# Re-ordered opening, split clearing of a staging buffer, and a new order in linear attention

**Trace summary.** One profiled execution on the slowest core, in us unless ns is written; L12 is line 12 of the kernel. 1 busy time (PEld: TensorE's weight loads), 2 busy tenths in 40 slices (PEclk: granted clock), 3 DMA queues, 4 the chain that ended last, 5 costly groups with the idle time before them and its releaser, 6 DMA issues.

```text
span 199.8 us, 4225 instructions; the slowest of 8 cores (196.2 to 199.8 us)
## 1 busy us (share of the span) xinstructions
PE 187.0 (94%) x1448; PEld 152.4 (76%) x1448; DVE 133.9 (67%) x419; ACT 107.5 (54%) x202; POOL 67.6 (34%) x114
## 2 busy tenths in 40 slices
PE   7299999999999599999999999999999999989995
PEld 2169997688688488879988889787877767757784
DVE  1616166569676987698348796969889968118860
ACT  2145487775468224433211428295697877984450
POOL 4634954654889931022222407220000000001410
PEclk9755999999999999999999999999999999999999
DMA  4599500000000000379399200000000000000000
GB/s 61 161 267 300 195 2 2 2 0 3 0 26 3 0 2 2 95 209 209 85 206 223 43 0 3 0 0 5 0 2 3 0 3 3 0 3 0 0 5 26
DMA packets 5246, 10.73 MB, mean 54 GB/s; under 512 B 709, under 2 KB 1607, under 8 KB 5098
## 3 DMA queue, kind: packets, MB, share of 16 engines
q1 hardware_dynamic: 5076, 10.46, 20.8%
q10 hardware_dynamic: 150, 0.01, 0.1%
HBM read 10.27 MB, written 0.20 MB: 52 GB/s over the span
## 4 chain that ended last, share of the span: by engine, by line
PE 81%; DVE 8%; POOL 4%; DMA 3%; issue 2%; ACT 1%; SPq 0%; DVEq 0%; ACTq 0%; POOLq 0%
PE bank L1224 11%; PE bank L1226 9%; PE bank L1225 9%; PE bank L1464 8%; PE bank L1572 6%; PE bank L1564 6%; PE bank L1511 5%; PE bank L1285 4%; DMA pool<-q_in 3%; DVE hn L875 3%; PE bank L1234 2%; PE bank L1556 2%; PE bank L1492 2%; PE bank L1545 2%; PE bank L1219 2%
## 5 line engine op out<-in xcount | busy, mean ns | idle before, releaser
L759 ACT ACTIVATE sg<-bank 128x512 f32<-128x512 f32 (+1 forms) x26 | 14.7, 580 | 21.8 <-PE bank L1226 16.4
L509 POOL TENSOR_SCALAR rtmp<-mv 128x2 f32<-128x2 f32 (+2 forms) x11 | 2.6, 239 | 68.3 <-DVE mv L865 68.1
L398 POOL TENSOR_TENSOR hbuf<-pool,gb 128x512 f32<-128x512 f32 x9 | 11.5, 1280 | 30.3 <-DMA gb<-cw_rows 13.2
L1129 DVE CUSTOM_DVE_ANT_0 hbuf<-bank,gb 128x1024 f32<-128x1024 f32 x16 | 19.0, 1222 | 3.6 <-PE bank L1564 1.8
L883 DVE TENSOR_TENSOR ul<-bank,uh 128x256 fp32r<-128x256 f32 (+2 forms) x19 | 8.5, 451 | 18.5 <-ACT uh L646 18.4
L875 DVE TENSOR_SCALAR hn<-x,mv,rs 128x128 f32<-128x128 f32 x42 | 16.2, 530 | 5.9 <-POOL rs L510 4.7
L1464 PEld LDWEIGHTS bank<-dw,hbuf 128*128 128x128 f32 x160 | 19.6, 191 | 0.8
L1464 PE MATMUL bank<-dw,hbuf 128*128 128x128 f32 x160 | 19.9, 276 | 0.0
L646 ACT ACTIVATE uh<-bank 128x256 fp32r<-128x256 f32 (+2 forms) x19 | 7.7, 410 | 20.1 <-PE bank L1234 20.0
L1285 PEld LDWEIGHTS bank<-w,hbuf 128*128 128x128 f32 x128 | 16.9, 200 | 1.6 <-issue 1.0
L1285 PE MATMUL bank<-w,hbuf 128*128 128x128 f32 x128 | 17.9, 285 | 0.2 <-ACT hbuf L684 0.2
(11 more groups left out here) (217 smaller groups left out, 478.2 us busy)
## 6 DMA issues: line engine op xcount, KB each, us to landing
gb<-cw_rows SPq DMA_DIRECT2D x20, 256.0 KB, 6.6
rope_t<-rope_in SPq DMA_DIRECT2D x1, 1024.0 KB, 12.4
gb<-gw_in SPq DMA_DIRECT2D x1, 640.0 KB, 6.8
gb<-uw_in SPq DMA_DIRECT2D x1, 640.0 KB, 9.1
dw<-dw_in SPq DMA_DIRECT2D x1, 640.0 KB, 10.1
pool<-q_in SPq DMA_DIRECT2D x2, 256.0 KB, 6.1
pool<-wa_in SPq DMA_DIRECT2D x1, 457.0 KB, 4.7
x<-x_in SPq DMA_DIRECT2D x2, 128.0 KB, 3.7
```

The lines of the kernel that those rows point to most:

```text
L1129: dve.tensor_tensor_reduce(to, psum[:, b:b + w], shade[t], 1.0, LEAST, ALU.add, ALU.max, mx[:, t, g * GH + h:g * GH + h + 1]).then_inc(a_f ...
```

**Starting point.**

- measured time, median of 3: 202.12 us (200.79 to 202.14)
- the profiled execution's own time: 201.57 us
- its span on the slowest core: 199.8 us (196.2 to 199.8 over the eight cores)
- TensorE busy: 187.0 us (94%)
- VectorE busy: 133.9 us (67%)
- ScalarE busy: 107.5 us (54%)
- GpSimd busy: 67.6 us (34%)
- mean granted TensorE clock, cores 0 to 7: 0.974 0.983 0.974 0.991 0.983 0.966 0.974 0.966

**Computes.**

```python
x = x + 0.5 * _L0_ffn_ref(_layernorm(x, axis=-1), ...)   # network, first time
x = x + _L0_attn_ref(_layernorm(x, axis=-1), ...)        # linear attention
x = x + 0.5 * _L0_ffn_ref(_layernorm(x, axis=-1), ...)   # network, second time
x = x + 0.5 * _L1_ffn_ref(_layernorm(x, axis=-1), ...)   # mixture of experts
x = x + _L1_attn_ref(_layernorm(x, axis=-1), ...)        # causal attention
x = x + 0.5 * _L1_ffn_ref(_layernorm(x, axis=-1), ...)

def _L0_ffn_ref(x, ln_gamma, ln_beta, fc1_q, fc1_scales, fc1_bias, fc2_q, fc2_scales, fc2_bias):
    ...
    h = (x - mu) * jax.lax.rsqrt(var + EPS) * ln_gamma + ln_beta
    y = jax.nn.silu(h.reshape(-1, H) @ w1 + fc1_bias)
    z = y @ w2 + fc2_bias
    return residual + 0.5 * z.reshape(residual.shape)

def _L0_attn_ref(x, Wq, Wk, Wv, Wp, bp, conv_w, conv_b):
    ...
    q = jax.nn.elu(q) + 1.0
    k = jax.nn.elu(k) + 1.0
    kv_state = jnp.einsum('bhnd,bhne->bhde', k, v)
    k_state = k.sum(axis=2)
    attn_out = jnp.einsum('bhnd,bhde->bhne', q, kv_state)
    denom = jnp.maximum(jnp.einsum('bhnd,bhd->bhn', q, k_state), 1e-06)[..., None]
    attn_out = (attn_out / denom).transpose(0, 2, 1, 3).reshape(b, s, d)
    xp = jnp.pad(x, ((0, 0), (1, 1), (0, 0)))
    local = xp[:, :-2, :] * conv_w[:, 0] + xp[:, 1:-1, :] * conv_w[:, 1] + xp[:, 2:, :] * conv_w[:, 2] + conv_b
    return (attn_out + local) @ Wp.T + bp
```

**Patch.**

- Opening: the load of the first weight is issued after the first piece of x, ahead of the second; VectorE normalizes the first half ahead of the dequantization; the moments of the second chunk stand between the splits; on TensorE the filler products are 13 and 3 in place of 12 and 2, and the bias product stands ahead of the second half's transposes.
- Clearing: the second token tile's windows of `stq` are cleared by GpSimd behind the low part of the attention weights, the first's by ScalarE at the opening (a copy of a zero, broadcast); the last 128 columns of each group of 640 are no longer cleared.
- GpSimd: the masks and ones are made ahead of the second chunk's deviation.
- ScalarE: the high part of the gate weights is copied in the first network; the residual of the second chunk is taken after the seventh Silu.
- Linear attention: transpose, state and key products of TensorE, and the copies and splits beside them, come in another order, with 2 filler products in place of 6.

```diff
@@ sync @@
             for c, (a, b) in enumerate(((0, 2), (2, CT), (CT, TB))):
                 sp.dma_start(x[:, a:b, :], xv[:, a:b, :]).then_inc(x_loaded[c], 16)
-                if c == 1:
+                if c == 0:
                     sp.dma_start(raw_q[:, 0, :], q1_in).then_inc(q_loaded, 16)
@@ gpsimd @@
-            rstd(1)
-            pool.wait_ge(hi_ready, 1)
-            pool.tensor_tensor(wl[:, :], raw_a, wh[:, :].bitcast(F32), ALU.subtract).then_inc(wl_ready, 1)
             pool.wait_ge(ident_ready, 1)
             pool.tensor_copy(identb[:, :], ident)
...
             pool.wait_ge(onesb_ready, 1)
+            rstd(1)
+            pool.wait_ge(hi_ready, 1)
+            pool.tensor_tensor(wl[:, :], raw_a, wh[:, :].bitcast(F32), ALU.subtract).then_inc(wl_ready, 1)
+            pool.memset(windows(1).bitcast(F32), 0.0).then_inc(stg_clear_too, 1)
             rstd(2)
...
             rstd(6)
-            pool.memset(stq[:, :, :].bitcast(F32), 0.0).then_inc(stg_clear, 1)
             rstd(7)
@@ windows, new @@
+        def windows(t):
+
+            return stq[:, t, :].rearrange("p (g n) -> p g n", g=G)[:, :, 0:GH * P]
@@ scalar: ffn @@
                     if n == 3:
                         ln(2 * p + 1)
+                        if p == FFN0:
+                            act.wait_ge(g_loaded, 32)
+                            act.activation(gh[:, :], raw_g, ACT.Copy).then_inc(hi_ready, 1)
+                    if n == 6:
                         residual(2 * p + 1)
@@ scalar: linear @@
                 kv_features(0)
                 kv_features(1)
+                high(3, 0)
                 q_features(0)
-                act.wait_ge(g_loaded, 32)
-                act.activation(gh[:, :], raw_g, ACT.Copy).then_inc(hi_ready, 1)
-                ln(3)
+                high(3, 1)
+                keep(3, 0)
+                keep(3, 1)
@@ scalar: opening @@
             act.activation(warm[:, :], warm[:, :], ACT.Silu)
+            act.wait_ge(still_ready, 1)
+            act.activation(windows(0), still[:, 0:1].unsqueeze(2).to_broadcast([P, G, GH * P]), ACT.Copy)\
+                .then_inc(stg_clear, 1)
@@ vector: linear @@
                 norm(3, 1)
+                split(3, 0)
                 k_map(1)
-                split(3, 0)
                 split(3, 1)
@@ vector: split_q @@
-                    dve.wait_ge(stg_clear, 1)
+                    dve.wait_ge(stg_clear_too if t else stg_clear, 1)
@@ vector: opening @@
             moments(0, 1)
+            norm(0, 0)
             dve.wait_ge(q_loaded, 16)
...
             dve.tensor_scalar(w1f, raw_q[:, 0, :], -128.0, None, ALU.add).then_inc(beta_ready, 1)
-            norm(0, 0)
             norm(0, 1)
...
             split(0, 0)
+            moments(1, 0)
             split(0, 1)
+            moments(1, 1)
             dve.wait_ge(b1_full, 1)
...
-            moments(1, 0)
-            moments(1, 1)
@@ tensor: ffn @@
                 unit(p, 1, 0)
-                if p == FFN0:
-                    biased_product()
@@ tensor: linear @@
                 q_product(0)
+                ln(3, 0)
+                state(range(0, 2))
                 take(5)
-                spin(5, 5)
-                ln(3, 0)
-                spin(5, 1)
-                state(range(0, 2))
+                spin(5, 2)
                 ln(3, 1)
+                kv_product(2)
                 state(range(2, 4))
-                kv_product(2)
                 kv_product(3)
...
-                local((2, 0), (2, 2))
+                local((2, 0))
                 turn(1)
                 project(0)
-                local((3, 0), (3, 2))
+                local((2, 2), (3, 0), (3, 2))
@@ tensor: opening @@
-            spin(0, 12)
+            spin(0, 13)
             pe.wait_ge(ident_ready, 1)
             ln(0, 0)
+            spin(4, 3)
...
                 .then_inc(scales_full, 1)
+            biased_product()
             ln(0, 1)
-            spin(4, 2)
             pe.wait_ge(w2_ready, 1)
```

More of the change, by code:

```diff
@@ L353, in macaron @@
             sem("s_full"), sem("kx_ready"), sem("o_full"), sem("yt_ready"), sem("yt_full"), sem("mix_ready"))
-        stg_clear = sem("stg_clear")
+        stg_clear, stg_clear_too = sem("stg_clear"), sem("stg_clear_too")
         rope_loaded, place_ready, end_loaded = sem("rope_loaded"), sem("place_ready"), sem("end_loaded")
```

**Estimate beforehand.** TensorE, busy for 94% of the span, was taken to set the end. Clearing 2.3, opening 1.2 and linear attention 0.5 us sum to 4.0 us, from 202.1 to 198.1 us, range 195.5 to 200.4.

**After the run.** The edit saved 2.5% of the run time.

The changed kernel takes 197.03 us (median of 5 runs, 196.17 to 197.22) where the kernel before takes 202.14 us: a ratio of 0.975, interval 0.970 to 0.979. It is faster by 5.1 us; 198.1 us had been forecast, with a range of 195.5 to 200.4 us. The profiled execution took 196.17 us, with spans of 189.9 to 194.5 us over the eight cores (196.2 to 199.8 before).

What follows compares the result with a forecast made beforehand.

Steps and rivals of the forecast that it cites:

- The clearing: Clearing of `stq` on GpSimd beside a VectorE normalization: splitting and moving it removes TensorE's 2.34 us idle, about 2.3 us gained.
- The opening: Start of the kernel up to the first network: shorter first wait and perhaps earlier clock rise, taken as 1.2 us, less sure.
- The first reason: Opening: normalizing the first half ahead of the dequantization cuts TensorE's 3.88 us wait for the first normalized tiles.
- the second half of x: Opening: it now queues behind 256 KB of weights, and VectorE takes its moments first; a counter-effect without its own size.
- the bias product: Opening: its 1.70 us only moves; with it ahead, dense products follow one another and the clock may rise earlier.
- Linear attention: Between query product and second half: transpose, state and key products replace fillers and a gate-weight copy, worth about 0.9 us.
- The late residual: Residual moved to late in the first network: delays the table load and returns about 0.4 us of linear attention's gain.

**Why the prediction was right, and where its steps missed.**

**The main cause.** The largest part of the gain is one stall taken away. The kernel before cleared 5120 elements per partition on GpSimd in one instruction of 4.37 us, and a normalization on VectorE that started 0.08 us behind it took 4.43 us in place of 0.60; TensorE stood idle 2.34 us for it. With the new clearing alone in the kernel before, it took 198.25 us beside 202.4 (ratio 0.981). That is 3.9 of the 5.5 us of device time that the whole change gave on the same chip, and 2.7 of 5.2 us in the mean core (the mean of the eight cores' spans). With only the old clearing put back into the changed kernel, it took 201.1 us, 0.994 of the time before. In the mean core the two views of the clearing do not give the same figure (2.7 us and 4.2 us), in part because the stall, while it stands, hides what the new order gains just ahead of it.

**The clearing: forecast 2.3 us, found 2.5 us in the trace, and more in the device time.** The forecast took TensorE's idle time. The distance between the transposes of the two halves, which fell from 3.6 to 1.1 us, gives 2.5.
**The opening: forecast 1.2 us, found 1.8 us in the mean core of one profile; the reasons given for it were not borne out.** The first reason was that normalizing the first half ahead of the dequantization cuts TensorE's first wait. The wait did fall, from 3.88 to 1.99 us in the slowest cores and from 2.20 to 1.28 in the mean. But with the load and the normalization put back the kernel took 198.5 us, and its mean core lost 0.5 us once each kernel is compared with the kernel before on its own chip, which these runs cannot tell from zero; its first transposes came no later than those of other kernels on that chip. The forecast also let the second half of x return something, since it queues behind 256 KB of weights: its moments began later, at 6.06 us for 5.11 in the mean core, but its normalization only at 8.12 for 7.98. The step that found no support is the bias product: the forecast let the clock rise earlier because the dense products then follow one another. With the bias product alone put back the kernel took 197.6 us, ratio 0.975 as the changed kernel's, and its mean core was 0.2 us slower, or 0.2 us faster against the kernel before on its own chip. What this move is worth these runs cannot tell from zero.

The granted clock did move, though. These windows are of one core in the kernel before (stretch, length, busy time of PE, PEld, DVE, ACT and POOL, granted clock, DMA share, GB/s):

```profile
8.00:12.00 4.00, 4.00 (x16) 2.72 (x14) 0.80 (x3) 1.92 (x5) 2.99 (x7) 0.50 0.83 204
12.00:16.00 4.00, 4.00 (x16) 3.70 (x17) 2.58 (x13) 1.88 (x3) 1.33 (x4) 0.50 0.97 265
16.00:20.00 4.00, 4.00 (x25) 3.78 (x25) 0.81 (x3) 1.97 (x4) 3.66 (x7) 0.76 1.00 300
```

The same windows of the same core in the changed kernel:

```profile
8.00:12.00 4.00, 3.82 (x23) 2.32 (x20) 2.94 (x11) 1.75 (x5) 3.53 (x9) 0.97 0.58 184
12.00:16.00 4.00, 3.95 (x19) 3.59 (x19) 2.23 (x10) 3.91 (x7) 3.30 (x12) 0.61 0.96 257
16.00:20.00 4.00, 4.00 (x35) 3.87 (x34) 1.24 (x4) 2.10 (x5) 3.74 (x6) 1.00 0.98 327
```

Before, it ran at half clock through both first windows; after, it kept nearly full clock until about 12 us. It differs from core to core: of the eight after, one never fell and one ran at 0.50 in both windows. By the clocks of the two profiles, as 2 x (1 - clock) x 30 us, the time at half clock in the first 30 us fell from 8.5 us to 4.7 us in the mean core. Products of 256 columns followed one another at 0.21 us in such a stretch of the slowest core before and at 0.12 us at full clock, so half of that time is lost: 1.9 us by estimate, about the whole gain of the opening. Over the whole of the timed runs it fell from 9.7 us to 5.7, of which the new clearing alone gave 1.2; with the bias product put back it was 5.3 us, with the load and the normalization put back 6.7, beside 9.1 for the kernel before on their chip. So the opening's gain goes with the clock, and which of the moves brought it is not shown. An earlier start alone does not explain it: in the core shown the first transposes came at 6.91 us before and at 7.74 after. The filler products that now stand right behind those transposes may have a part, which was not tried.

**Linear attention: forecast 0.9 us less 0.4 us returned, found 0.7 us less 0.2 us.** Transpose, state and key products took the place of fillers, and the distance from the first product with attention weights to the bias product of linear attention fell from 9.54 to 8.91 us in the slowest cores. The late residual did delay the table load and with it the first attention product, which waited 0.34 us for the low part. Both terms had the right sign and were somewhat too large. Neither part was put back alone, so this rests on the traces.

**A term that was not foreseen: 0.5 us in the second network.** The new place of the residual holds for the second network as well. Before, ScalarE took the residual's 1.65 us at 61.15 us, ahead of a Silu, and TensorE waited for that Silu at 63.62 us; after, three Silus come first and that wait is gone. The first two lines are of the kernel before, the last three of the changed one:

```profile
61.15 1.65 ACT L672 ACTIVATE x<-x,own 128x128 f32<-128x128 f32 x4 [0.61 <-POOL own L522]
...
63.62 1.13 PE L1285 MATMUL bank<-w,hbuf 128*128 128x128 f32 x8 [0.24 <-ACT hbuf L684]
...
59.70 2.12 ACT L688 ACTIVATE hbuf<-bank,b,small 128x512 f32<-128x512 f32 x3 [1.58 <-PE bank L1238]
...
60.79 1.05 PE L1297 MATMUL bank<-w,hbuf 128*128 128x128 f32 x8
...
61.70 1.65 ACT L676 ACTIVATE x<-x,own 128x128 f32<-128x128 f32 x4
```

From the first products of the second chunk to the next transposes it is 5.40 us before and 4.93 after. With the old clearing put back this gain vanished from the end of the stretch, where the transposes of the two halves then stood 4.1 us apart instead of 3.6, since the clearing set the time of the second. This accounts for 0.5 us of the 1.5 us by which the two views of the clearing differ. Another 0.4 us is the difference of the two chips (198.4 and 198.0 us for the mean core of the kernel before); the last 0.6 us stays open, and single runs of the changed kernel differ by more (191.8 to 193.8 us in the mean core).

**The sum.** Forecast 4.0 us; measured 5.1 us, and 5.2 us in the mean core. In device time, which was forecast, the term that was too small is the clearing: 3.9 us where 2.3 had been taken. All the rest of the change gave about 1.6 us on that chip where 1.7 had been taken, and that is partly luck: the reasons for the opening's 1.2 us found no support, its gain came with the granted clock, and the second network's gain had not been foreseen.

**What to carry to other kernels.**

A clearing that nobody waits for can still cause the longest wait of a stage: look for instructions of one engine that take many times their usual length, and at what starts beside them on another engine, before looking at dependences. Give such work to an engine that idles in the opening, or to a stretch where VectorE runs what it does not hold up, as the subtraction of 0.42 us here; cutting it into pieces at the same place is no reliable cure. When parts of a change meet at the same wait, measure each alone and each left out, as the two need not agree, and compare each with the kernel before on the same chip: about half of what one part seemed to lose here went with the chip.

**What the runs showed of the hardware that was not expected.**

Ten GpSimd clearings of 0.53 us back to back shut out a VectorE normalization of 0.60 us in six of eight cores, where it took about 4.8 us; in the two others it got through in 0.60 and 1.51 us. Behind a wait of TensorE of 2.33 us the granted clock fell to half in one core, and behind 2.34 us it did not in another of the same execution; with the old clearing put back it fell behind 2.8 us in none of eight.
